# Two cross-attention layers: maxima rows copied in three parts, a second gelu tile, the mask loaded last, and a new order of the work

### What is the reference?

```
# layer 0: 32 query heads of 8, 8 key/value heads, per sequence
q = x @ Wq + bq; k = ctx @ Wk + bk; v = ctx @ Wv + bv
scores = einsum('bkgld,bksd->bkgls', q, k) / sqrt(8) + mask0
out = softmax(scores) @ v
x = layer_norm(out @ Wo + bo + x) * gamma + beta
# layer 1: 16 heads of 16
q = layer_norm(x) @ q_w + q_b; k = ctx @ k_w + k_b; v = ctx @ v_w + v_b
scores = where(mask1, q @ k.T / sqrt(16), lowest)
hidden = (softmax(scores) @ v) @ cproj_w + cproj_b + x
y = gelu(layer_norm(hidden) @ fc_w + fc_b) @ proj_w + proj_b
return hidden + y
```

### What does the change do?

The layer 0 maxima go out as three transfers of one row each, and each waits for its own part alone; in layer 1, where there were three transfers already, each now waits for its own part. The tile `hT` exists twice, and `gelu` waits for the `down` of two blocks earlier. The mask is the last of SyncE's opening loads instead of the fourth, and the identity is the last of ScalarE's. Transfers and loads can be issued from either queue; most layer 1 ones stay on SyncE, some move, and the weights are spread over both. In the opening TensorE does `qk(1)` and `vv(0)` ahead of the flag's transpose and leaves `vv(1)` for later; the splitting of `qk` for blocks 0, 1 and in part 3 moves from GpSimd to VectorE; and every engine has a new order of calls. The diff is cut to its core.

```diff
         def put_maxima0(eng, b):
-            eng.wait_ge(S["m0_split"], 3 * (b + 1))
-            eng.dma_start(QS0[b % 2][M0:M0E], m0p[:]).then_inc(S["m0_in"], 16)
+            for j in range(3):
+                eng.wait_ge(S["m0_split"], 3 * b + j + 1)
+                eng.dma_start(QS0[b % 2][M0 + j:M0 + j + 1], m0p[j * H0:(j + 1) * H0]).then_inc(S["m0_in"], 16)
...
+        def put_maxima1(eng, b):
+            for j in range(3):
+                eng.wait_ge(S["m1_split"], 3 * b + j + 1)
+                eng.dma_start(QS1[b % 2][M1 + j:M1 + j + 1], m1p[:, j]).then_inc(S["m1_in"], 16)
...
             def opening():
-                qk(0); k1(0); turn_flag(); qk(1); vv(0); vv(1); k1(1)
+                qk(0); qk(1); vv(0); turn_flag(); k1(0); k1(1)
...
-                out1(6); up(5, 1); turn1(7); flip1(7); down(5); flipy(6); out1(7); up(6, 0); up(6, 1); flipy(7); down(6)
-                up(7, 0); up(7, 1); down(7)
+                exp1(7, 3); down(4); flip1(6); flipy(5); sums1(7); out1(6); turn1(7); up(5, 0); flip1(7); flipy(6); up(5, 1)
+                out1(7); up(6, 0); up(6, 1); flipy(7); down(5); up(7, 0); up(7, 1); down(6); down(7)
...
             sp.dma_start(xTs[:, 1], xT[1]).then_inc(S["in_xc1"], 16)
-            sp.dma_start(maskq[:], mask.rearrange("b q k -> q b k")).then_inc(S["in_mask"], 16)
             sp.dma_start(cTs[:, 1], cT[1]).then_inc(S["in_xc1"], 16)
             sp.dma_start(w_v[:], wv).then_inc(S["in_wv"], 16)
             sp.dma_start(vec[:, 0:VB], vecs[0:VB].partition_broadcast(P)).then_inc(S["in_vb"], 16)
+            sp.dma_start(maskq[:], mask.rearrange("b q k -> q b k")).then_inc(S["in_mask"], 16)
...
-            dq0_write(0); dk0_write(0); load_bias(); k0_stack(0); dk1_write(0); tokens(2); rows_in(0); k1_stack(0); dk0_write(1)
-            dk1_write(1); rows_in(1); k0_stack(1); tokens(3); m0_rows(0); k1_stack(1); rows_in(2); dq0_write(2); dk1_write(2)
+            dk0_write(0); dq0_write(0); tokens(2); k0_stack(0); q0_stack(0, 1); dk0_write(1); tokens(3); rows_in(0)
+            dk1_write(0); tokens(4); k0_stack(1); rows_in(1); q0_stack(1, 1); m0_rows(0); dq0_write(2); dk0_write(2)
...
-            zero_pads(0); clear_values(0); one_values(0); zero_pads(1); clear_values(1); one_values(1); abs_max()
-            clear_values(2); one_values(2); k1_out(0); set_flag(); clear_values(3); one_values(3); v_out(0); v_out(1); k1_out(1)
+            clear_values(0); one_values(0); zero_pads(0); zero_pads(1); qk_rest(0); qk_low(0); clear_values(1); one_values(1)
+            abs_max(); clear_values(2); one_values(2); qk_rest(1); v_out(0); qk_low(1); set_flag(); k1_out(0); k1_out(1)
...
             def gelu(b, h):
                 act.wait_ge(S["a_full"], AR.count("up", b, h))
-                if h == 0 and b >= 1:
-                    act.wait_ge(S["v_full"], VR.count("down", b - 1))
+                if h == 0 and b >= 2:
+                    act.wait_ge(S["v_full"], VR.count("down", b - 2))
...
-            scale_biases(); one_rows(0); one_rows(1); one_rows(2); qk_rest(0); one_rows(3); qk_low(0); key_bias(); k1_rest(0)
-            one_rows(4); k1_low(0); clamp_mask(); qk_rest(1); one_rows(5); qk_low(1); k1_rest(1); k1_low(1); x_bias(0)
+            scale_biases(); k1_rest(0); k1_low(0); clamp_mask(); qk_rest(2); qk_low(2); k1_rest(1); k1_low(1); key_bias()
+            k1_rest(2); k1_low(2); qk_low(3); x_bias(0); one_rows(0); qk_rest(4); x_bias(1); one_rows(1); k1_rest(3)
```

More of the change, by code:

```diff
@@ L162, in build @@
         yT = sb("yT", [P, C, P])
-        hT = sb("hT", [P, FC, P])
+        hT = [sb(f"hT{i}", [P, FC, P]) for i in range(2)]
         def scratch(name, shape):
@@ new lines, in write_queries1, with stack_keys1 @@
+        def write_queries1(eng, b):
+            eng.wait_ge(S["q1_lo"], b + 1)
+            eng.dma_start(dq1[b].rearrange("j (c d) h t -> (d h) (j c) t", c=C),
+                         q1p[:].rearrange("p j (c t) -> p (j c) t", c=C)).then_inc(S["dq1_w"], 16)
+        def stack_keys1(eng, b):
+            if b >= NK1:
+                eng.wait_ge(S["a_full"], AR.count("exp1", b - NK1, T1 - 1))
+            else:
+                eng.wait_ge(S["set_pool"], 3 + b)
+            eng.wait_ge(S["set_kbd"], 16)
+            eng.wait_ge(S["dk1_w"], 16 * (b + 1))
+            stack_keys(eng, b, dk1[b], KS1[b % NK1], D1, "k1_in")
+            if b >= 1:
+                eng.wait_ge(S["k1_m"], 16 * b)
+            eng.dma_start(KS1[b % NK1][R1:M1], dkb[b].unsqueeze(0).unsqueeze(0).broadcast_to([1, H1, P])).then_inc(S["k1_m"], 16)
@@ new lines, in stack_queries1 @@
+        def stack_queries1(eng, b):
+            if b >= 2:
+                eng.wait_ge(S["a_full"], AR.count("exp1", b - 2, T1 - 1))
+            else:
+                eng.wait_ge(S["set_pool"], b + 1)
+            eng.wait_ge(S["dq1_w"], 16 * (b + 1))
+            stack_queries(eng, b, dq1[b], QS1[b % 2], D1, "q1_in")
+        def put_maxima1(eng, b):
+            for j in range(3):
+                eng.wait_ge(S["m1_split"], 3 * b + j + 1)
+                eng.dma_start(QS1[b % 2][M1 + j:M1 + j + 1], m1p[:, j]).then_inc(S["m1_in"], 16)
@@ new lines, in fetch_tokens, with fetch_rows, load_vectors @@
+        def fetch_tokens(eng, b):
+            if b >= 3:
+                eng.wait_ge(S["in_xc"], 32 * (b - 2))
+            eng.dma_start(xTs[:, b], xT[b]).then_inc(S["in_xc"], 16)
+            eng.dma_start(cTs[:, b], cT[b]).then_inc(S["in_xc"], 16)
+        def fetch_rows(eng, b):
+            if b >= 1:
+                eng.wait_ge(S["in_r"], 16 * b)
+            eng.dma_start(res[:, b], x[b]).then_inc(S["in_r"], 16)
+        def load_vectors(eng):
+            eng.dma_start(vec[:, VB:], vecs[VB:].partition_broadcast(P)).then_inc(S["in_vec"], 16)
@@ new lines, in load_out0, with load_query1, load_out1, load_up @@
+        def load_out0(eng):
+            eng.dma_start(w_o[:], wo).then_inc(S["in_wo"], 16)
+        def load_query1(eng):
+            eng.dma_start(w_q1[:], wq1).then_inc(S["in_wq1"], 16)
+        def load_out1(eng):
+            eng.dma_start(w_cp[:], wcp).then_inc(S["in_wcp"], 16)
+        def load_up(eng, c):
+            eng.dma_start(w_fc[:, c], wfc[:, c]).then_inc(S["in_wfc"], 16)
+        def load_down(eng, a_):
+            eng.dma_start(w_pj[:, a_ * TH:(a_ + 1) * TH], wpj[:, a_ * TH:(a_ + 1) * TH]).then_inc(S["in_wpj"], 16)
@@ L403, in max1 @@
                     pe.wait_ge(S["k1_m"], 16 * (b + 1))
-                    if b == 0:
-                        pe.wait_ge(S["set_pool"], 2 + NK1)
+                    if b < NK1:
+                        pe.wait_ge(S["set_pool"], 3 + b)
                 bank = fill(VR, "max1", b, k)
@@ L471, in down @@
                     pe.wait_ge(S["in_wpj"], 32)
-                tokens_out(fill(VR, "down", b)[:, 0:D], hT, w_pj).then_inc(S["v_full"], 1)
+                tokens_out(fill(VR, "down", b)[:, 0:D], hT[b % 2], w_pj).then_inc(S["v_full"], 1)
             def turn_flag():
@@ L503, in program @@
[L503 to L510, removed]
@@ new lines, in program @@
+                exp0(1, 1); exp0(1, 2); flip0(0); exp0(1, 3); max0(2, 4); max0(2, 5); max0(2, 6); exp0(1, 4); exp0(1, 5)
+                max0(2, 7); exp0(1, 6); exp0(1, 7); out0(0); neg0(2); k1(4); qk(5); sums0(1); max0(3, 0); max0(3, 1); exp0(2, 0)
+                turn0(1); exp0(2, 1); max0(3, 2); exp0(2, 2); max0(3, 3); exp0(2, 3); flip0(1); exp0(2, 4); max0(3, 4)
+                exp0(2, 5); max0(3, 5); flipx(0); exp0(2, 6); exp0(2, 7); max0(3, 6); max0(3, 7); out0(1); q1(0); neg0(3)
+                sums0(2); max0(4, 0); max0(4, 1); qk(6); turn0(2); k1(5); max0(4, 2); flip0(2); exp0(3, 0); max0(4, 3)
@@ new lines, in program @@
+                neg1(2); flip1(1); flipx(4); max0(7, 0); max0(7, 1); turn0(5); exp0(6, 0); out1(1); exp0(6, 1); q1(4); flip0(5)
+                max1(3, 0); max1(3, 1); max1(3, 2); exp0(6, 2); max0(7, 2); exp1(2, 0); exp1(2, 1); exp1(2, 2); max0(7, 3)
+                out0(5); max0(7, 4); max1(3, 3); exp1(2, 3); exp0(6, 3); vv(6); exp0(6, 4); sums1(2); neg1(3); exp0(6, 5)
+                exp0(6, 6); max0(7, 5); exp0(6, 7); max0(7, 6); down(0); max0(7, 7); sums0(6); neg0(7); flipx(5); exp1(3, 0)
@@ new lines, in program @@
+                exp1(3, 1); turn0(6); turn1(2); q1(5); max1(4, 0); flip0(6); max1(4, 1); max1(4, 2); flip1(2); exp1(3, 2)
+                out0(6); exp1(3, 3); exp0(7, 0); exp0(7, 1); exp0(7, 2); max1(4, 3); vv(7); exp0(7, 3); exp0(7, 4); exp0(7, 5)
+                sums1(3); exp0(7, 6); neg1(4); exp0(7, 7); out1(2); turn1(3); flipx(6); sums0(7); q1(6); flipy(1); turn0(7)
+                flip1(3); max1(5, 0); max1(5, 1); exp1(4, 0); max1(5, 2); flip0(7); max1(5, 3); exp1(4, 1); exp1(4, 2)
+                exp1(4, 3); up(1, 0); out0(7); neg1(5); up(1, 1); flipy(2); out1(3); sums1(4); down(1); turn1(4); flipx(7)
@@ new lines, in program @@
+                up(2, 0); q1(7); flip1(4); up(2, 1); max1(6, 0); max1(6, 1); flipy(3); out1(4); exp1(5, 0); exp1(5, 1)
```

(118 more changed lines are left out.)

170 lines of the change are left out of this document (42 added, 128 removed).

### What does the profiler show before the change?

How to read it: one execution, slowest core, us unless ns; L and a number is a source line. 1 busy time by engine, 2 the same in 40 slices (tenths; PEclk the granted TensorE clock), 3 DMA queues, 4 the chain that set the end, 5 groups by cost and what they waited for, 6 DMA issues and landing times.

```text
span 242.2 us, 5278 instructions
## 1 busy us (share of the span) xinstructions
PE 208.8 (86%) x1825; PEld 166.9 (69%) x1825; DVE 147.4 (61%) x383; ACT 136.7 (56%) x323; POOL 76.3 (31%) x112
## 2 busy tenths in 40 slices
PE   8397069969698969969989999999999999989874
PEld 8386055746467837727769875678998898878773
DVE  6749135767489999977778896656833363033000
ACT  2332218556476859427567866886378848842330
POOL 1887243435256571332061043043522010022000
PEclk9779959999799999988999999999999999999998
DMA  6657997968737856551415016021130400000000
GB/s 194 206 133 191 270 194 190 250 162 203 202 86 172 205 136 148 152 145 40 112 54 121 1 34 156 3 45 58 37 88 24 97 26 2 24 0 23 3 24 24
DMA packets 34612, 25.66 MB, mean 106 GB/s; under 512 B 24984, under 2 KB 30488, under 8 KB 34584
## 3 DMA queue, kind: packets, MB, share of 16 engines
q1 hardware_dynamic: 31392, 19.71, 33.9%
q10 hardware_dynamic: 3192, 5.59, 8.2%
HBM read 18.82 MB, written 6.16 MB: 103 GB/s over the span
## 4 chain that ended last, share of the span: by engine, by line
PE 57%; DMA 16%; DVE 7%; ACT 6%; SPq 5%; issue 3%; POOL 3%; ACTq 1%; DVEq 0%
PE VB L272 19%; PE AB L464 11%; DMA QS<-m0p 6%; PE AB L354 4%; PE AB L368 4%; DMA maskq<-in_mask 3%; PE AB L434 3%; PE VB L338 3%; DMA QS<-m1p 3%; PE AB L424 3%; DMA QS<-dq 3%; PE AB L277 2%; PE AB L261 2%; ACT prob L981 2%; PE VB L266 2%
## 5 line engine op out<-in xcount | busy, mean ns | idle before, releaser
L701 DVE TENSOR_REDUCE negm<-VB 128x4 f32<-128x512 f32 x64 | 40.7, 682 | 11.9 <-PE VB L338 11.7
L981 ACT ACTIVATE prob<-AB 128x512 f32<-128x512 f32 x64 | 34.9, 618 | 17.7 <-PE AB L354 17.7
L464 PE MATMUL AB<-yT,w_fc 128*128 128x128 f32 x256 | 31.5, 277 | 0.1
L338 PE MATMUL VB<-KS,QS 96*128 96x128 bf16 x256 | 22.1, 227 | 10.7 <-DMA QS<-dq 9.3
L272 PE MATMUL VB<-w_pj,hT 128*128 128x256 f32 x128 | 29.3, 382 | 2.2 <-ACT hT L1019 2.2
L464 PEld LDWEIGHTS AB<-yT,w_fc 128*128 128x128 f32 x256 | 29.9, 192 | 1.2 <-ACT yT L944 0.5
L338 PEld LDWEIGHTS VB<-KS,QS 96*128 96x128 bf16 x256 | 17.8, 102 | 16.9 <-DMA QS<-dq 10.6
L1019 ACT ACTIVATE hT<-AB,col 128x128 f32<-128x128 f32 x64 | 18.3, 368 | 18.8 <-PE AB L464 18.7
L272 PEld LDWEIGHTS VB<-w_pj,hT 128*128 128x128 f32 x128 | 23.8, 190 | 5.7 <-ACT hT L1019 2.7
L354 PE MATMUL AB<-QS,KS 99*128 99x512 bf16 x64 | 21.4, 405 | 6.8 <-DMA QS<-m0p 6.1
L708 DVE TENSOR_REDUCE negm<-VB 128x4 f32<-128x512 f32 x32 | 20.4, 683 | 2.8 <-PE VB L409 2.6
(11 more groups left out here) (107 smaller groups left out, 411.1 us busy)
## 6 DMA issues: line engine op xcount, KB each, us to landing
dk<-k1p SPq DMA_DIRECT2D x8, 192.0 KB, 3.2
KS<-dk SPq DMA_DIRECT2D x8, 192.0 KB, 3.0
dq<-q1p SPq DMA_DIRECT2D x8, 192.0 KB, 2.4
QS<-dq SPq DMA_DIRECT2D x8, 192.0 KB, 3.0
dq<-qkp SPq DMA_DIRECT2D x14, 96.0 KB, 3.2
QS<-dq SPq DMA_DIRECT2D x20, 64.0 KB, 2.9
QS<-dq SPq DMA_DIRECT2D x12, 96.0 KB
xTs<-in_xT SPq DMA_DIRECT2D x8, 128.0 KB, 3.5
```

Of the source, the lines that this page charges most:

```text
L338: last = mm(bank[:, j * P:(j + 1) * P], QS0[b % 2][0:M0, k * G0 + j], KS0[b % 2][0:M0, k], start=j == 0, stop=not masked, skip_group_check ...
L464: last = mm(bank[:, m * P:(m + 1) * P], w_fc[:, c, r * P:(r + 1) * P], yT[:, c], start=m == 0 and c == 0, stop=c == C - 1, skip_group_chec ...
L701: v.tensor_reduce(negm0[:, k * TH:(k + 1) * TH], VR.bank("max0", b, k)[:].rearrange("p (g k) -> p g k", g=TH), AX.X, ALU.max, negate=True) ...
L981: a(prob0[k][:].rearrange("p h t -> p (h t)"), AR.bank("exp0", b, k)[:], ACT.Exp).then_inc(S["a_free"], 1)
```

### How long did it take before?

| | |
|---|---|
| time, median of 3 | 247.24 us (245.21 to 250.07) |
| profiled execution | 244.02 us, span 242.2 us |
| PE busy | 208.8 us (86%) |
| DVE, ACT, POOL busy | 147.4, 136.7, 76.3 us |
| mean granted TensorE clock | 0.955 of full speed |

### Did it help?

Faster: a run takes 6.8% less time than it did.

The changed kernel takes 228.09 us (median of 4, 226.87 to 230.46) against 246.23 us (median of 4, 243.49 to 250.07): a ratio of 0.932, with a 95% interval of 0.919 to 0.945. The profiled execution took 226.87 us, its span is 225.1 us. Some executions of either kernel fall in a slower state, and all ratios here are formed without these, so that they can differ a little from the quotient of the medians beside them.

A forecast was written before the change was run, and what follows sets the result against it. TensorE was taken to set the pace from about 40 us on. Terms 4 + 2 + 1.5 = 7.5 us, less about 1 us, gave 6.5 us, so 247.2 becomes 240.7; predicted 240.5 us, range 234 to 248.

The forecast's parts named there:

- the opening: First 40 us: block 1's query split moves from GpSimd to VectorE, its DRAM write starts about 4 us sooner; credited 4 us.
- the three-part maxima transfers: Layer 0 maxima: two of three rows leave while VectorE splits the last; about 2 of 6.1 us waited go.
- the second gelu tile: At the end, last `up` and the `down` before it overlap the gelus; about 1.5 of 2.2 us waited for `hT` go.
- new waits of the reordered middle: Middle of the kernel: the reordering adds new waits, a charge of about 1 us against the gains.
- most of TensorE's idle time lies in the opening: Until about 40 us TensorE mostly waits for block 1's stacked queries: 7.8 us in one wait, 9.3 in all.
- GpSimd's clamping of the mask: Opening: takes 2.77 us on GpSimd ahead of block 1's query split, which starts at 18.66 us; write starts at 21.78.
- The strongest way to the other side: Late mask delays score products, maxima issues fill SyncE's queue: opening gains nothing, middle loses 3 us, 250 us; slower-by-over-2% chance 0.09.

### Why was the prediction right in direction and wrong in size?

**The forecast and the step that failed.** The forecast was 240.5 us, with 234 to 248 as the range; the kernel took 228.1 us. The sum credited the opening with 4 us, the three-part maxima transfers with 2 us and the second gelu tile with 1.5 us, and charged 1 us for new waits of the reordered middle. The step that failed is this charge: it priced the reordered middle only as a source of new waits, and the new order by itself turned out to be worth 17 us (230.7 against 247.8). The terms for the opening, the transfers and the tile were mis-sized as well, as told below.

**The main cause.** The kernel went from 246.2 to 228.1 us because of the new order of the calls. With the new order alone (whole maxima transfers, one gelu tile, mask and identity loaded where they were) the kernel took 230.7 us against 247.8, a ratio of 0.928, where the whole change has 0.932. About half of that is one thing in the order: the loads of the up, down and second output weights no longer run beside the layer 0 maxima for which TensorE waits. With these loads alone moved later, in the old order, the kernel took 241.1 us against 249.0 (0.961). The transfer of block 2's maxima rows, 24 KB, then took 3.9 us instead of 6.1, and TensorE's waits for the layer 0 maxima fell from 6.1 to 1.7 us. The traces show this wait shrink, but they do not account for the whole 3.9%: the waits for layer 1's maxima grew at the same time from 1.5 to 3.8 us. The loads are issued by ScalarE and the maxima by SyncE, so two queues did not keep them apart. The Trainium skill, page "DMA: Bandwidth & Descriptors", section "Issuing engines are not separate DMA queues", says that transfers started by any of these engines run on the same 16 DMA engines and interleave; the 6.1 and 3.9 us agree. The changed kernel itself still has one such pair: a 4 KB row of layer 1's maxima took 4.8 us, issued 0.6 us behind a 512 KB load, and TensorE waited 2.6 us for it.

**The rest of the order.** About 3 points of the ratio (0.961 to 0.928) remain, and their cause stays open. Moving the opening's transfers as well, with TensorE's own list as it was, gave nothing more: 241.8 us, 0.967. TensorE then stopped for 2.9 and 2.8 us at the next calls in its list. That points to lists of the engines and queues that must match each other. But the changed kernel has new lists on all five engines, and no run has TensorE's new list, or the new order of the computing calls of the others, alone. One number speaks for TensorE's part. The run just named and the changed kernel with whole transfers have the same mean granted clock, 0.969, and the same 1,825 matmuls, yet TensorE is busy for 207.9 us in the first and for 203.2 us in the second. No run shows why.

**Where the idle time lay.** The prediction said that most of TensorE's idle time lies in the opening, up to about 40 us. The trace of the kernel before has 14.2 of the 33.4 us there. The change took 3.1 us out of the opening, nothing between 40 and 100 us, and 8.3 us behind 100 us, where the prediction expected only the gelu tile's 1.5 us and part of the maxima's 2.

**The opening was credited with 4 us for a split taken off GpSimd.** The prediction took GpSimd's clamping of the mask for what held up the split of block 1's queries, and expected the write to DRAM 4 us sooner. With that split alone moved to VectorE the write was issued only 0.4 us sooner, because the first of the three parts, made by ScalarE, was not there before 17.4 us. In the changed kernel, where TensorE forms block 1's queries earlier, it was issued 2.9 us sooner. With the split alone moved the kernel took 243.9 us against 247.8 (0.981, interval 0.972 to 0.990), so the size came out about right, but by luck: the long wait for block 1 went only from 7.8 to 6.8 us and changed its object, from the stacked queries to the stacked keys. SyncE had those behind a stack of layer 1, and their write took 6.6 us beside loads of 640 and 256 KB. I had read the chain of the queries and not that of the keys, which ran beside it. With that chain also mended, layer 1's stacks put off, the kernel took 255.2 us against 248.1: the stacks then stood ahead of block 5's maxima, which were issued 8.3 us after VectorE had finished them, and TensorE's waits for maxima rose to 13.7 us.

**The three-part transfers were credited with 2 us, and they cost time.** On the old order they made the kernel slower, 251.4 against 247.8 us (1.015), and the changed kernel without them took 223.9 us (0.902 against 0.932). The last row is what TensorE waits for. On the old order its transfer took 5.1 us where the whole one took 4.3. Meanwhile SyncE's queue was held 3.7 us instead of 0.8, in part by waiting for the rows; counted from the end of the split, SyncE was free again after 2.2 us instead of 0.9. In the new order the waits for the layer 0 maxima did go, 2.0 us, but the transfers behind them in the queue came later: the waits for the stacked queries were 4.8 us with the parts and 0.7 us without, and those for layer 1's maxima 2.6 us and none. The Trainium skill, page "DMA: Bandwidth & Descriptors", section "Anatomy of one DMA — SWDGE (gpsimd) path", says of GpSimd's path that most of a small transfer's time is a fixed cost that does not shrink with its size. These transfers are issued by SyncE; of the three-part ones in the old order the quickest took 1.9 us for 8 KB, which points the same way.

**The second gelu tile was credited with 1.5 us, out of the 2.2 us waited for it.** The sign was right, the size was not: in the changed kernel with a single tile the time was 237.8 us against 248.1 (0.958, where two tiles have 0.932), so it is worth about 6.4 us. The term was sized by the old order's wait. In the new order the last blocks need the tile more: without it TensorE stopped for 3.0 and 2.3 us, and the granted clock was 0.91 from 200 us on, where it was 0.99 with two tiles.

**Waits were priced once.** Of the 17.1 us by which the span fell, 11 us are idle time of TensorE and 6 us are its busy time, for the same 1,825 matmuls. Behind the 7.8 us wait the kernel before ran at a granted clock of 0.70 (a mean of the levels 1.2 and 2.4 GHz) from 30 to 40 us; the changed one ran at 1.00 there. The sum of the prediction held no such term. How much of the 6 us is the clock is not shown.

**The strongest way to the other side**, the mask loaded last and the longer queue, came true in part: TensorE waited 2.5 us for the mask's reduction, and the queue is where the three-part transfers lose. Neither outweighed the order. The mask ahead of block 1's tokens cost as much: with the new order and the mask loaded fourth TensorE waited 4.5 us for these tokens.

### What carries over to other kernels?

A large load that is needed much later should not be issued beside a small transfer for which the busiest engine waits, even from another queue; look for it in the timelines of all queues around each slow small transfer, and look again after moving it, for it may have found another one. Splitting a small transfer helps only if the last piece gets there sooner, and each piece holds its queue until its data is ready and delays what stands behind it. When a whole order is changed, price it by the waits it can remove in every stage, from a table of idle time by stage, and expect that removed waits also change the busy time.

### What was not expected of the hardware?

The same transfer of 24 KB took 3.9 us from issue to landing without, and 6.1 us with, 1,024 KB of loads issued by another engine within 0.6 us of it. Three transfers of 8 KB held SyncE's queue for 1.8 us when their data was ready, against 0.8 us for one of 24 KB. What a gap of TensorE does to the clock behind it was not the same each time: in the kernel before, the stretch from 30 to 40 us, behind the gap of 7.8 us, had a mean granted clock of 0.70; in the changed kernel a gap of 2.3 us at 40.9 us was followed by 1.00 (40 to 60 us), and the stretch with the gap of 2.6 us at 90.8 us (80 to 100 us) had 0.83.
